# State-space scan: a quarter of the product with C moves from VectorE to GpSimd in 11 of 16 states

## What was changed

In the 11 states other than 2, 5, 7, 9 and 11, VectorE multiplies three quarters of h by C, and GpSimd the last. For that ScalarE copies C's row from PSUM to a new tile `c_row`, between its decays of quarters 2 and 3. GpSimd does its quarter of step g ahead of the gain of step g + 2. TensorE's last identity product of the step, and VectorE's scan of the last quarter in the step after, wait for it. The tile `bc_rest` goes: the split of C subtracts in place in `bc`, and so waits for the store of B's rows; that store is issued in state 3 ahead of the load of B's row, where it was in state 4.

```diff
@@ -1597,6 +1597,8 @@
 
 
 
+
+    SHARED_N = [n for n in range(NS) if n not in (2, 5, 7, 9, 11)]
     RING = 2
     BOTH = 2 * NS
     STATES = NCH * NS
@@ -1615,7 +1617,6 @@
         dtx = s.sb("dtx", [P, 2, KI, CH])
         mag = s.sb("mag", [P, 2, CH])
         bc = s.sb("bc", [P, CH])
-        bc_rest = s.sb("bc_rest", [BC, CH])
         bc_mid = s.sb("bc_mid", [BC, CH], BF16)
         bc_low = s.sb("bc_low", [BC, CH], BF16)
         c_part = s.sb("c_part", [BC, 2, CH], BF16)
@@ -1623,6 +1624,7 @@
         gain = s.sb("gain", [P, 2, KI, CH])
         h = s.sb("h", [P, KI, CH])
         ch = s.sb("ch", [P, 2, KI, CH])
+        c_row = s.sb("c_row", [P, CH])
         last = s.sb("last", [P, NS, KI])
         z = s.sb("z", [P, 2, CH])
         ps_y = s.ps("ps_y", [P, KI, CH])
@@ -1653,7 +1655,9 @@
         h_ready = s.sem("h_ready")
         last_ready = s.sem("last_ready")
         c_spread = s.sem("c_spread")
+        c_copied = s.sem("c_copied")
         ch_ready = s.sem("ch_ready")
+        ch_ready_pool = s.sem("ch_ready_pool")
         y_added = s.sem("y_added")
         y_done = s.sem("y_done")
         z_loaded = [s.sem(f"z_loaded{u}") for u in range(2)]
@@ -1662,6 +1666,8 @@
 
         def cols(c):
             return slice(c * CH, (c + 1) * CH)
+
+        shared = {g: i for i, g in enumerate(g for g in range(STATES) if g % NS in SHARED_N)}
 
         order = [("bc", 0, 0)]
         for c in range(NCH):
@@ -1711,7 +1717,7 @@
                 store_b(0)
                 for c in range(NCH):
                     for n in range(NS):
-                        if n == 4 and c + 1 < NCH:
+                        if n == 3 and c + 1 < NCH:
                             store_b(c + 1)
                         load_b(c * NS + n)
                         if n == 5:
@@ -1763,6 +1769,8 @@
                     if n == 0 and c >= 1:
                         pe.wait_ge(y_done, c)
                     for m in range(KI):
+                        if m == KI - 1 and g in shared:
+                            pe.wait_ge(ch_ready_pool, shared[g] + 1)
                         mm = pe.matmul(ps_y[:, m, :], ident[:], ch[:, g % 2, m, :], start=(n == 0), stop=(n == NS - 1))
                     mm.then_inc(y_added, 1)
 
@@ -1838,6 +1846,12 @@
                         act.activation(decay[:, i % 2, :], dt[:, c % 2, m, :], ACT.Exp,
                                        scale=a_col[:, m, n:n + 1]).then_inc(decay_ready, 1)
 
+                def copy_c(g):
+                    act.wait_ge(c_spread, g + 1)
+                    if shared[g] >= 1:
+                        act.wait_ge(ch_ready_pool, shared[g])
+                    act.activation(c_row[:], ps_c[:], ACT.Copy).then_inc(c_copied, 1)
+
                 def keep_last(g):
                     act.wait_ge(h_ready, g * KI + KI)
                     act.activation(last[:, g % NS, :], h[:, :, CH - 1], ACT.Copy).then_inc(last_ready, 1)
@@ -1851,7 +1865,10 @@
                 decays(0, range(2))
                 for g in range(STATES):
                     c, n = divmod(g, NS)
-                    decays(g, range(2, KI))
+                    decays(g, range(2, 3))
+                    if g in shared:
+                        copy_c(g)
+                    decays(g, range(3, KI))
                     if g + 1 < STATES:
                         decays(g + 1, range(0, 1))
                     keep_last(g)
@@ -1877,11 +1894,12 @@
                         pool.wait_ge(c_spread, (c - 1) * NS)
                     pool.tensor_copy(part, bc[0:BC, :]).then_inc(bc_step, 1)
                     pool.wait_ge(bc_step, at + 1)
-                    pool.tensor_tensor(bc_rest[:], bc[0:BC, :], part, ALU.subtract).then_inc(bc_step, 1)
+                    pool.wait_ge(b_stored, 16 * (c + 1))
+                    pool.tensor_tensor(bc[0:BC, :], bc[0:BC, :], part, ALU.subtract).then_inc(bc_step, 1)
                     pool.wait_ge(bc_step, at + 2)
-                    pool.tensor_copy(bc_mid[:], bc_rest[:]).then_inc(bc_step, 1)
+                    pool.tensor_copy(bc_mid[:], bc[0:BC, :]).then_inc(bc_step, 1)
                     pool.wait_ge(bc_step, at + 3)
-                    pool.tensor_tensor(bc_low[:], bc_rest[:], bc_mid[:], ALU.subtract).then_inc(bc_step, 1)
+                    pool.tensor_tensor(bc_low[:], bc[0:BC, :], bc_mid[:], ALU.subtract).then_inc(bc_step, 1)
                     pool.wait_ge(bc_step, at + 4)
                     pool.tensor_copy(c_part[BOTH:2 * BOTH, c % 2, :], bc_mid[BOTH:2 * BOTH, :]).then_inc(bc_step, 1)
                     pool.wait_ge(bc_step, at + 5)
@@ -1908,6 +1926,14 @@
                     pool.tensor_tensor(gain[:, g % 2], dtx[:, c % 2], b_row[:, g % RING, :].unsqueeze(1).to_broadcast([P, KI, CH]),
                                        ALU.mult).then_inc(gain_ready, 1)
 
+                def times_c(g):
+                    i = shared[g]
+                    pool.wait_ge(c_copied, i + 1)
+                    pool.wait_ge(h_ready, (g + 1) * KI)
+                    if g >= 2:
+                        pool.wait_ge(y_added, g - 1)
+                    pool.tensor_tensor(ch[:, g % 2, KI - 1, :], h[:, KI - 1, :], c_row[:], ALU.mult).then_inc(ch_ready_pool, 1)
+
                 def gate(c, m):
                     i = c * KI + m
                     y_c = xs_t[:, m, cols(c)]
@@ -1920,6 +1946,8 @@
                     rates(0, m)
                 for g in range(STATES):
                     c, n = divmod(g, NS)
+                    if g - 2 in shared:
+                        times_c(g - 2)
                     make_gain(g)
                     job = job_at(c, n - 2)
                     if job and job[0] == "bc":
@@ -1929,6 +1957,9 @@
                         rates(job[1], job[2])
                     if n in (2, 3, 4, 5) and c >= 1:
                         gate(c - 1, n - 2)
+                for g in (STATES - 2, STATES - 1):
+                    if g in shared:
+                        times_c(g)
                 for m in range(KI):
                     gate(NCH - 1, m)
 
@@ -1951,6 +1982,8 @@
                     for m in range(KI):
                         i = g * KI + m
                         dve.wait_ge(decay_ready, i + 1)
+                        if m == KI - 1 and g - 1 in shared:
+                            dve.wait_ge(ch_ready_pool, shared[g - 1] + 1)
                         dve.tensor_tensor_scan(h[:, m, :], decay[:, i % 2, :], gain[:, g % 2, m, :],
                                                last[:, n, m:m + 1], ALU.mult, ALU.add).then_inc(h_ready, 1)
 
@@ -1959,7 +1992,10 @@
                     dve.wait_ge(h_ready, (g + 1) * KI)
                     if g >= 2:
                         dve.wait_ge(y_added, g - 1)
-                    dve.tensor_tensor(ch[:, g % 2], h[:], ps_c[:].unsqueeze(1).to_broadcast([P, KI, CH]),
+                    if g in shared:
+                        dve.wait_ge(c_copied, shared[g] + 1)
+                    mine = KI - 1 if g in shared else KI
+                    dve.tensor_tensor(ch[:, g % 2, 0:mine, :], h[:, 0:mine, :], ps_c[:].unsqueeze(1).to_broadcast([P, mine, CH]),
                                       ALU.mult).then_inc(ch_ready, 1)
 
                 def finish(c):
```

## The computation

```python
xs = silu(causal_conv(x_p) + conv_b)              # (1, 4096, 512)
dt = softplus(xs @ dt_w.T + dt_b)
Bp, Cp = xs @ B_proj_w.T, xs @ C_proj_w.T         # (1, 4096, 16) each
A = -exp(A_log)                                   # (512, 16)
def step(h, inp):
    a = exp(dt_t[..., None] * A)
    b = dt_t[..., None] * B_t[:, None, :] * x_t[..., None]
    h = a * h + b
    y_t = einsum('bdn,bn->bd', h, C_t)
    return (h, y_t)
y = (scan(step) + D_param * xs) * silu(z)
out = y @ out_proj_w.T
```

## The kernel as it stood

| what | value |
|---|---|
| median of the runs | 4662.27 us |
| profiled execution's own time | 4662.15 us |
| its span in the profile | 4660.4 us |
| granted TensorE clock, mean | 0.923 |
| VectorE busy | 3056.5 us (66%) |
| TensorE busy | 3890.5 us (83%) |
| ScalarE busy | 2308.8 us (50%) |
| GpSimd busy | 2292.8 us (49%) |
| first and last product with C begin | 3321.9 and 4319.7 us |

### One profiled run, no edit

How to read it: one execution, slowest core, us unless ns; L and a number is a source line. 1 busy time by engine, 2 the same in 40 slices (tenths; PEclk the granted TensorE clock), 3 DMA queues, 4 the chain that set the end, 5 groups by cost and what they waited for, 6 DMA issues and landing times. The chain is left out here.

```text
span 4660.4 us, 61407 instructions
## 1 busy us (share of the span) xinstructions
PE 3890.5 (83%) x19743; PEld 1920.3 (41%) x19750; DVE 3056.5 (66%) x3772; ACT 2308.8 (50%) x4695; POOL 2292.8 (49%) x2655
## 2 busy tenths in 40 slices
PE   8799999999999999539999997555677777776789
PEld 2333333333333333239888886222223323332333
DVE  5578778878888788334333332555599999999322
ACT  4477777777777777414333332222344444443111
POOL 2445454353223122067777776642577777776000
PEclk8899999999999999869999998677789999998799
DMA  5533222231211212149999997331111111111000
GB/s 191 166 95 86 60 76 76 53 79 42 76 44 46 74 48 49 34 141 339 328 324 328 324 320 225 144 115 56 63 41 43 39 39 43 43 41 41 6 27 23
DMA packets 237726, 511.31 MB, mean 110 GB/s; under 512 B 48649, under 2 KB 114079, under 8 KB 231188
## 3 DMA queue, kind: packets, MB, share of 16 engines
q1 hardware_dynamic: 193764, 397.79, 27.5%
q0 software_dynamic: 43664, 109.80, 7.4%
HBM read 411.20 MB, written 104.60 MB: 111 GB/s over the span
## 5 line engine op out<-in xcount | busy, mean ns | idle before, releaser
L764 DVE TENSOR_REDUCE attn_part_max<-attn_score_q 128x2 f32<-128x1024 f32 (+1 forms) x1152 | 1298.1, 1162 | 304.8 <-PE attn_score_q L1007 202.5
L906 ACT ACTIVATE attn_prob<-attn_score 128x512 f32<-128x512 f32 (+3 forms) x2304 | 1158.6, 566 | 392.4 <-PE attn_score L1045 388.1
L1045 PE MATMUL attn_score<-attn_q_rows,attn_k_rows 99*128 99x512 bf16 (+3 forms) x2304 | 745.3, 365 | 4.1 <-ACT attn_prob L906 4.1
L1908 POOL TENSOR_TENSOR mb_gain<-mb_dtx,mb_b_row 128x2048 f32<-128x2048 f32 x128 | 579.2, 4525 | 272.9 <-DVE mb_h L1954 245.9
L1954 DVE TENSOR_TENSOR_SCAN mb_h<-mb_decay,mb_last,mb_gain 128x512 f32<-128x512 f32 x512 | 617.7, 1265 | 73.1 <-POOL mb_gain L1908 27.9
L1063 PE MATMUL attn_acc<-attn_prob,attn_v_all 128*32 128x512 f32 (+3 forms) x4608 | 624.2, 569 | 6.7 <-DVE attn_part_max L764 4.1
L1838 ACT ACTIVATE mb_decay<-mb_dt,mb_a_col 128x512 f32<-128x512 f32 x512 | 350.0, 686 | 416.0 <-DVE mb_h L1954 413.2
L1007 PE MATMUL attn_score_q<-attn_k_rows,attn_q_rows 96*128 96x512 bf16 x1792 | 534.7, 379 | 10.7 <-DVE attn_v_all L755 6.2
L1766 PE MATMUL mb_ps_y<-mb_ch,mb_ident 128*128 128x512 f32 x1024 | 539.1, 677 | 1.9 <-DVE mb_ch L1962 1.9
L1297 PE MATMUL exp_ps_h<-exp_x_k,exp_w_gu 128*128 128x128 f32 x3840 | 483.1, 276 | 3.1 <-DMA exp_w_dn<-in_down 3.1
L1045 PEld LDWEIGHTS attn_score<-attn_q_rows,attn_k_rows 99*128 99x128 bf16 x2304 | 216.2, 96 | 649.7 <-ACT attn_prob L906 415.5
(11 more groups left out here) (258 smaller groups left out, 5045.9 us busy)
## 6 DMA issues: line engine op xcount, KB each, us to landing
exp_w_gu<-in_gate_up SPq DMA_DIRECT2D x320, 512.0 KB
csin_got<-y_rows POOLq DMA_DIRECT2D x32, 1024.0 KB
mb_b_row<-b_rows SPq DMA_DIRECT2D x128, 256.0 KB
exp_w_dn<-in_down SPq DMA_DIRECT2D x320, 64.0 KB
num_rows<-attn_acc_sb SPq DMA_DIRECT2D x128, 128.0 KB
attn_half<-num_rows SPq DMA_DIRECT2D x32, 512.0 KB, 5.6
qk_rows<-qkv_part SPq DMA_DIRECT2D x32, 384.0 KB
attn_q_rows<-qk_rows SPq DMA_DIRECT2D x128, 96.0 KB
```

The lines of the kernel that those rows point to most:

```text
L764: dve.tensor_reduce(part_max[:, p % PART_RING, 2 * a:2 * a + 2, q:q + 1], score_q[:, item % 2, :, 0:width], AX_X, ALU.max).then_inc(max_ta ...
L906: act.activation(prob[:, s % 2, r, lo:CH], score[:, item % 3, lo:CH], ACT.Exp, scale=DH ** -0.5).then_inc(score_taken, 1)
L1045: pe.matmul(score[:, item % 3, lo:CH], k_rows[0:ROWS + 3, k0:k0 + P], q_rows[0:ROWS + 3, p % Q_RING, lo:CH], start=True, stop=True).then_i ...
L1908: pool.tensor_tensor(gain[:, g % 2], dtx[:, c % 2], b_row[:, g % RING, :].unsqueeze(1).to_broadcast([P, KI, CH]), ALU.mult).then_inc(gain_ ...
```

## Measured

The kernel now needs 0.57% more time.

After the change the kernel takes 4690.98 us (five runs, 4687.22 to 4693.29), against 4662.27 us before: a ratio of 1.0057, with a 95% interval of 1.0043 to 1.0072. It is slower, by 28.7 us. The profiled execution has a span of 4691.4 us, 31.0 us more than before.

A forecast was written before the change was run, and what follows sets the result against it. VectorE's scans and multiplication by C were taken to set the scan's end. From 4662 us, minus 50 saved, plus 57 for the queue order, plus 5 for GpSimd and ScalarE, gave 4674 us; 4650 to 4694 us in 8 of 10 cases.

The forecast's parts named there:

- Main cause: SyncE's queue in the scan: next chunk's B store ahead of state 3's row delays gains; 61 us, some 3.5 already lost.
- The landing of the row: State 3's 256 KB row of B, issued behind the store: lands some 3 us after its issue.
- The sum over the states: Late gains in the scan: 9.2 us in six chunks, about 5.5 us in the first, 61 us.
- slips: Smaller delays in a chunk's scan beside those of states 3, 4 and 6: 0.5 us.
- lost already: Some 3.5 us of the 61 us queue cost, claimed to be lost in the kernel before the change.
- The saving: VectorE's multiplication by C: a quarter less, 0.57 us per shared state, 50.3 us over 88 states.
- the cost beside the queue: GpSimd's quarters of about 1.27 us and ScalarE's copies of about 0.6 us mostly fit; 5 us allowed in all.
- The strongest other side: Held-back rows cost only half, 29 us, as bc is copied earlier; kernel near 4646 us; chance of faster 0.14.

## Review

### Why the prediction was right in direction and range, and where its sum missed

- **Main cause: right.** The prediction said that the saving on VectorE would be eaten by the order of SyncE's queue: with the store of the next chunk's B ahead of it, state 3's row of B waits until that chunk's B and C have been projected and copied. This is the main cause. With the store put back and all else kept, the changed kernel went from slower (ratio 1.0057) to faster (ratio 0.9967, 4645.05 against 4659.65 us). With the store moved alone and no work moved, the kernel before took 4706.97 us, 47.3 us more. VectorE's wait for the gain is 27.9 us before, 97.3 us after, 82.0 us with the move alone and 39.4 us with the store put back.
- **The landing of the row: about right.** The prediction took some 3 us. In the trace after, the row is issued at 3593.58 and the gain that waits for it starts at 3597.05, 3.5 us later. The Trainium skill, page "SBUF — State Buffer", section "The DMA setup-cost knee", puts a transfer at a fixed part of about 2 us plus its bytes over 436 GB/s, an estimate of 2.6 us for 256 KB by that page. The trace shows more here, where another two transfers follow within a microsecond.
- **The sum over the states: near, but small.** It had 2.7 us for state 3, 4.2 us for state 4, 1.8 us for state 6 and 0.5 us of slips, 61 us in all. Measured: 2.8 to 3.3 us, about 4.2 us (3.0 us in the first chunk), 2.5 to 3.0 us, 0.6 us, and 69.4 us in all. It then took off 3.5 us as lost already. No wait for the gain bears that out: the 27.9 us before the change are one single wait at the start of the stage. A loss of that size before the change is in state 2, whose scan waits 0.3 to 0.6 us for the decay in each of seven chunks; it did not go, but became 0.6 to 2.3 us.
- **The saving: a little large.** Three quarters of the product took 1.75 us where the prediction scaled 2.29 us down to 1.72 us; 46.9 us came, not 50.3.
- **The step that failed: the cost beside the queue.** The prediction allowed 5 us in all for GpSimd's quarters and ScalarE's copy, and nothing for TensorE. The work on GpSimd and ScalarE shows in small waits: with the store put back, 11.5 us for the gain in states 6 and 7 and 2.7 us more for the decay. What was left out is larger. In states 11 and 13 of a chunk VectorE adds a part of the output projection and waits for TensorE to end it; these waits, with two at the end of the stage, grew by 16.9 us, from 27.9 to 44.8 us. They belong to the moved work and not to the store: 27.9 us with the store moved alone, 41.6 us with the store put back. By the trace most of the growth is TensorE's clock. Before the change the identity products ahead of the projection took 3.60 us in state 11 of all seven chunks, and VectorE did not wait; in state 13 they fell to the lower clock (5.29 us at a mean of 0.68 in one chunk), and VectorE waited 1.66 us. After the change it waits in state 11 of five chunks, 1.66 to 2.98 us; there these products took 5.29 to 6.45 us, as far as a row shows all eight together; in state 13 of four chunks they took 6.00 to 6.17 us, with waits of 3.08 to 3.24 us. In the one chunk where both ran in 3.60 us, VectorE waited not at all in state 11 and 0.50 us in state 13. So its earlier arrival accounts for some 3.5 us in seven chunks, an estimate from that one, and the slower products for the rest. What lowered the clock more often is open. With the addition one state later, the change cost 0.16% instead of 0.57%; in the kernel before, the same move gained nothing (1.0006), since the waits came back at the decay and at the end of the chunk. So the 16.9 us are the wait as the trace has it; what would be left of it under every other order is not settled.
- **The strongest other side.** The prediction had the row's cost cut to half, because the copy of B and C would come earlier in the faster scan, and the kernel faster, near 4646 us. The copy came no earlier in the scan: over the seven chunks it starts 1.7 to 3.3 us into state 2's scan, where it was 1.3 to 1.7 us before. In the chunk with 3.3 us the products by the identity ahead of it took 6.40 us instead of 5.18.

The predicted 4674 us are 17 us below the 4691 us measured. In busy time and waits the forecast was 12.2 us more than before, and the trace has 30.3 us: 3.4 us too much saving, 8.4 us too little queue cost, 3.5 us taken off as lost already, and 16.9 us of TensorE's wait left out, against the 5 us allowed for GpSimd and ScalarE and 9.1 us (2.7 and 6.4) by which two other waits of VectorE shrank. That the time fell into the range is in part luck: a cost that was left out was as large as the distance.

### What to carry to other kernels

Read a small reordering in a diff as its own change: in a queue that works in order, a wait on a transfer holds back all that is queued behind it, and here that outweighed everything the moved work gave back. Ask of each load which wait it now stands behind, and what its landing releases: one row of B, some 3 us late for VectorE, held up the gains of states 3 and 4 and, in part, 6. And a saving on the engine that sets the pace counts only up to the next point where that engine meets another: move work off it, and look at what it will then wait for.

### What the runs showed of the hardware

TensorE's clock moved though no matmul was added. TensorE's rows ahead of the two projections of one chunk's output (states 11 and 13), in the timeline of the kernel before (start us, duration us, idle time before):

```profile
3654.56 0.39 PE L1758 MATMUL mb_ps_c<-mb_c_part,mb_sel 96*128 96x512 bf16 x1 [3.39 <-DVE mb_ch L1962]
3654.79 3.60 PE L1766 MATMUL mb_ps_y<-mb_ch,mb_ident 128*128 128x512 f32 x8
...
3669.93 5.29 PE L1766 MATMUL mb_ps_y<-mb_ch,mb_ident 128*128 128x512 f32 x8
```

and in that of the kernel after, state 11 of the same chunk and, three chunks on, state 11 again with VectorE's addition in state 13:

```profile
3666.26 0.39 PE L1764 MATMUL mb_ps_c<-mb_c_part,mb_sel 96*128 96x512 bf16 x1 [3.03 <-DVE mb_ch L1998]
3666.49 5.29 PE L1774 MATMUL mb_ps_y<-mb_ch,mb_ident 128*128 128x512 f32 x8
...
4063.75 0.39 PE L1764 MATMUL mb_ps_c<-mb_c_part,mb_sel 96*128 96x512 bf16 x1 [2.85 <-DVE mb_ch L1998]
4063.98 3.60 PE L1774 MATMUL mb_ps_y<-mb_ch,mb_ident 128*128 128x512 f32 x8
...
4085.66 0.69 DVE L2012 TENSOR_TENSOR x_t<-x_t,mb_misc 128x512 f32<-128x512 f32 x1 [0.50 <-PE mb_misc L1754]
```

The windows over the products of state 11, before and after, and over the middle of those after (window, us, busy time of TensorE, its weight loads, VectorE, ScalarE and GpSimd, then granted clock, DMA share, GB/s):

```profile
3654.70:3658.20 3.50, 3.50 (x9) 1.58 (x9) 3.49 (x3) 1.38 (x2) 3.42 (x3) 1.00 0.06 20
```

```profile
3666.40:3671.60 5.20, 5.20 (x9) 2.18 (x9) 5.11 (x5) 2.43 (x5) 5.12 (x3) 0.67 0.03 13
3667.00:3670.00 3.00, 3.00 (x5) 1.35 (x4) 3.00 (x4) 1.38 (x2) 3.00 (x1) 0.50 0.00 0
```

The same eight matmuls took 3.60 us at a granted clock of 1.00 (2.4 GHz), and 5.29 us at a mean of 0.67, with 0.50 (1.2 GHz) in their middle. Each follows a pause of TensorE, and its length alone does not tell which clock comes: after 3.39 us they took 3.60 us, after 3.03 us 5.29 us, and after 2.85 us 3.60 us in the last chunk above, but 5.29 us (from 3532.52) in another chunk of the kernel after. The Trainium skill, page "TensorE: Matmul & The Clock Gate", section "HAM oscillation — how this bites in real kernels", has waits between groups of matmuls send the engine back to its lower clock; the slow products here agree with it, at 0.67 after a pause, while the full clock after pauses as long does not. The prediction did not reckon with the clock at all. Over the whole kernel its mean moved little, from 0.923 to 0.918, and to 0.925 with the store put back.
